# Gates travel with the scattered rows, and gathering transfers add into x

## What was changed

A scattered row grows from 128 to 132 floats. The last four hold the difference of the token's two gates, the second gate, and the numbers of its two experts. VectorE works out the gate of each row of a block from them and from the block's expert, and scales the block's outputs by it as it takes them out of PSUM. The gathering transfers add the rows to x themselves, for four tiles the first expert's rows and then the second's. VectorE no longer multiplies and adds; it waits for a tile's two transfers and takes its statistics.

```diff
+ROW = D + 4
...
-        zero_e = sb("zero_e", [P, E * TG])
+        zero_e = sb("zero_e", [P, ROW])
...
-        slots_in = [nc.dram_tensor(f"slots_in{g}", (NBS[g] * SW, D), F32, kind="Internal").ap() for g in range(GR)]
+        slots_in = [nc.dram_tensor(f"slots_in{g}", (NBS[g] * SW, ROW), F32, kind="Internal").ap() for g in range(GR)]
...
                         pool.indirect_dma_start(out=slots_in[g], out_offset=bass.IndirectOffsetOnAxis(ap=pos[:, k, t:t + 1], axis=0),
-                                                in_=z_all[:, t, :], in_offset=None).then_inc(s[f"b_sc{g}"], 16)
+                                                in_=z_row[:, t, :], in_offset=None).then_inc(s[f"b_sc{g}"], 16)
...
-                for m in range(2 * GT[g]):
-                    k, t = m % 2, tiles0 + m // 2
-                    if g == 0:
-                        if m >= RING:
-                            pool.wait_ge(s["b_add"], m - RING + 1)
-                        to, done = yg[:, m % RING, :], gathered[m % RING]
-                    else:
-                        to, done = y_last[:, m, :], last_in[m // 2]
-                    pool.indirect_dma_start(out=to, out_offset=None, in_=slots_out[g],
-                                            in_offset=bass.IndirectOffsetOnAxis(ap=pos[:, k, t:t + 1], axis=0)).then_inc(done, 16)
+                for i in range(0, GT[g], CT):
+                    for k in range(2):
+                        for j in range(i, i + CT):
+                            t = tiles0 + j
+                            if k == 1:
+                                pool.wait_ge(added[j], 32 * g + 16)
+                            pool.indirect_dma_start(out=x[:, t, :], out_offset=None, in_=slots_out[g],
+                                                    in_offset=bass.IndirectOffsetOnAxis(ap=pos[:, k, t:t + 1], axis=0),
+                                                    compute_op=ALU.add).then_inc(added[j], 16)
...
-                ch.done(dve.tensor_scalar(part[:, :, tiles], part[:, :, tiles], tg[:, 2:3], 0.5, ALU.mult, ALU.mult))
+                ch.link(dve.tensor_scalar(part[:, :, tiles], part[:, :, tiles], tg[:, 2:3], 0.5, ALU.mult, ALU.mult))
+                ch.done(dve.tensor_tensor(z_row[:, tiles, D], part[:, 0, tiles], part[:, 1, tiles], ALU.subtract))
+                ch.done(dve.tensor_copy(z_row[:, tiles, D + 1], part[:, 1, tiles]))
+                ch.done(dve.tensor_copy(z_row[:, tiles, D + 2], pick[:, 0, tiles]))
+                ch.done(dve.tensor_copy(z_row[:, tiles, D + 3], pick[:, 1, tiles]))
...
-                ch.link(dve.tensor_scalar(expert[:, NB0[g]:NB0[g] + nb], expertf[:, 0:nb], float(E - 1), None, ALU.min))
+                ch.link(dve.tensor_scalar(expertf[:, blocks], expertf[:, blocks], float(E - 1), None, ALU.min))
+                ch.done(dve.tensor_copy(expert[:, blocks], expertf[0:1, blocks]))
...
-                dve.tensor_copy(y_row[:, r, :, :], bank[2 + r % 2][:, 0:SW].rearrange("p (t d) -> p t d", d=D))\
-                    .then_inc(s["b_yr"], 1)
+                for t in range(SW // P):
+                    ins = dve.tensor_scalar(y_row[:, r, t, :], bank[2 + r % 2][:, t * D:(t + 1) * D], row_gate[:, r, t:t + 1], None,
+                                            ALU.mult)
+                ins.then_inc(s["b_yr"], 1)
+
+            def gates_of(n):
+
+                r = n % DEEP
+                dve.wait_ge(got_x[r], nth(n, r))
+                ch.link(dve.scalar_tensor_tensor(row_gate[:, r, :], x_row[:, r, :, D + 2], expertf[:, n:n + 1], x_row[:, r, :, D],
+                                                 ALU.is_equal, ALU.mult))
+                ch.link(dve.tensor_tensor(row_gate[:, r, :], row_gate[:, r, :], x_row[:, r, :, D + 1], ALU.add))
...
-            def combine(t):
-
-                for m in (2 * t, 2 * t + 1):
-                    i = m - 2 * GT[0]
-                    if i < 0:
-                        dve.wait_ge(gathered[m % RING], 16 * (m // RING + 1))
-                    else:
-                        dve.wait_ge(last_in[i // 2], 32)
-                    wait(dve, s["b_add"], m)
-                    rows = yg[:, m % RING, :] if i < 0 else y_last[:, i, :]
-                    dve.scalar_tensor_tensor(x[:, t, :], rows, part[:, m % 2, t:t + 1], x[:, t, :],
-                                             ALU.mult, ALU.add).then_inc(s["b_add"], 1)
-                dve.wait_ge(s["b_add"], 2 * t + 2)
-                tile_stats(t, 1)
+            def added_stats(tiles):
+
+                for t in tiles:
+                    dve.wait_ge(added[t % TG], 32 * (t // TG + 1))
+                    tile_stats(t, 1)
 
             def block_work(n):
 
                 if n + 1 < NALL:
+                    gates_of(n + 1)
                     silu_product(n + 1)
...
             for c in range(HC):
                 c_add(c)
-                combine(first + c)
             layer_norm(4, slice(0, HT))
...
-            combine(first + 4)
-            combine(first + 5)
+            added_stats(range(HT, HT + 4))
             shifted(0)
-            combine(first + 6)
+            added_stats(range(HT + 4, HT + 6))
             gated_tokens(0)
-            combine(first + 7)
+            added_stats(range(HT + 6, HT + 8))
             rows_in(0)
             for i in range(CAP // 8):
                 eight_best(i)
-                if i in (1, 3, 5):
-                    combine(first + 8 + i // 2)
             numbers()
-            combine(first + 11)
...
                 if 2 <= b < 6:
-                    combine(first + 10 + b)
-                if b == 5:
+                    added_stats(range(HT + 4 + 2 * b, HT + 6 + 2 * b))
+                if b == 6:
                     layer_norm(3, slice(HT, T))
```

More of the change, by code:

```diff
@@ L62 @@
 ROUTED = EARLIER + LATES
-RING = 8
 CAP = 2 * N // E
@@ L138, in build @@
         all16 = sb("all16", [P, P], BF16)
-        block_start = sb("block_start", [1, NB])
+        block_start = sb("block_start", [P, NB])
         eps = sb("eps", [P, 1])
@@ L195, in build @@
         cnt_i = sb("cnt_i", [P, 2, E], I32)
-        zero_e = sb("zero_e", [P, E * TG])
+        zero_e = sb("zero_e", [P, ROW])
         posf = sb("posf", [P, 2, T])
         pos = sb("pos", [P, 2, T], U32)
-        starts = sb("starts", [1, NB, E])
-        expertf = sb("expertf", [1, NB])
+        starts = sb("starts", [P, NB, E])
+        expertf = sb("expertf", [P, NALL])
+        row_gate = sb("row_gate", [P, DEEP, TPB])
         expert = sb("expert", [1, NALL], U32)
@@ L214, in build @@
         area_h = sb("area_h", [P, 4096])
-        area_z = sb("area_z", [P, 4096])
+        area_z = sb("area_z", [P, T * ROW])
         area_m = sb("area_m", [P, 3072])
@@ L230, in build @@
         wb = area_w[:, 0:4096].rearrange("p (r w) -> p r w", r=DEEP)
-        x_row = area_w[:, 4096:5120].rearrange("p (r t d) -> p r t d", r=DEEP, d=D)
-        y_row = area_w[:, 5120:6144].rearrange("p (r t d) -> p r t d", r=DEEP, d=D)
-        xt = area_w[:, 6144:6656].rearrange("p (u n) -> p u n", u=2)
+        x_row = area_w[:, 4096:5152].rearrange("p (r t d) -> p r t d", r=DEEP, d=ROW)
+        y_row = area_w[:, 5152:6176].rearrange("p (r t d) -> p r t d", r=DEEP, d=D)
+        xt = area_w[:, 6176:6688].rearrange("p (u n) -> p u n", u=2)
         one_hot = area_w[:, 4096:5120].bitcast(F16).rearrange("p (u k n) -> p u k n", u=2, k=FC)
@@ L236, in build @@
         gated = area_w[:, 6144:8192].rearrange("p (u k n) -> p u k n", u=2, k=FC)
-        yg = area_k[:, 3072:4096].rearrange("p (r d) -> p r d", d=D)
         taken = [area[:, 0:4096].rearrange("p (e b s) -> p e b s", e=E, s=CAP) for area in (area_k, area_w)]
@@ L242, in build @@
         hid0 = area_h[:, 0:2 * FC * SW].rearrange("p (u f n) -> p u f n", u=2, f=FC)
-        zt2 = [area_w[:, o:o + 2 * CW].rearrange("p (u n) -> p u n", u=2) for o in (0, 6656)]
+        zt2 = [area_w[:, o:o + 2 * CW].rearrange("p (u n) -> p u n", u=2) for o in (0, 6688)]
         zt2d = [area[:, o:o + 2 * CW].rearrange("p (u n) -> p u n", u=2) for area, o in ((area_h, 0), (area_w, 3072))]
@@ L249, in build @@
             + [area_w[0:S, 3072 + CW * (c % 2):3072 + CW * (c % 2 + 1)] for c in range(HC)]
-        y_last = area_w[:, 0:2 * HT * D].rearrange("p (m d) -> p m d", d=D)
         z_last = area_w[:, 0:HT * D].rearrange("p (t d) -> p t d", d=D)
-        z_all = area_z[:, :].rearrange("p (t d) -> p t d", d=D)
-        yt = [area[:, :].rearrange("p (b e s) -> p b e s", b=HB, e=E) for area in (area_z, area_k)]
+        z_row = area_z[:, :].rearrange("p (t d) -> p t d", d=ROW)
+        z_all = z_row[:, :, 0:D]
+        yt = [area[:, 0:4096].rearrange("p (b e s) -> p b e s", b=HB, e=E) for area in (area_z, area_k)]
         cell = area_m[:, 0:T * S].rearrange("p (t s) -> p t s", s=S)
@@ L275, in build @@
             r_z k_zd k_za p_z p_again ln4_in ln3_in ln2_in r_tz r_zt r_lg r_d r_exp
-            b_hot b_rank b_read b_pos xs_clear b_sc0 b_sc1 b_tx b_xt b_up b_tanh b_act b_y b_yr b_add
```

(42 more changed lines are left out.)

## The program it belongs to

```python
def _L0_ffn_ref(x, Wg, W1, W2):
    h = x.reshape(-1, d)
    logits = h @ Wg.T
    scores, idx = jax.lax.top_k(logits, 2)
    scores = jax.nn.softmax(scores.astype(jnp.float32), axis=-1).astype(x.dtype)
    up = jnp.einsum('nd,edf->enf', h, W1)
    act = jax.nn.silu(up)
    out = jnp.einsum('enf,efd->ned', act, W2)
    sel = jnp.take_along_axis(out, idx[:, :, None], axis=1)
    y = jnp.sum(scores[:, :, None] * sel, axis=1)
    return y.reshape(b, t, d)
...
x = x + jnp.tanh(g_xattn[0]) * _L0_xattn_ref(_layernorm(x, axis=-1), ...)
x = x + jnp.tanh(g_ffn[0]) * _L0_ffn_ref(_layernorm(x, axis=-1), L0_ffn_Wg, L0_ffn_W1, L0_ffn_W2)
x = x + jnp.tanh(g_xattn[1]) * _L1_xattn_ref(_layernorm(x, axis=-1), ctx_1024, ctx_1024, ...)
x = x + jnp.tanh(g_ffn[1]) * _L1_ffn_ref(_layernorm(x, axis=-1), L1_ffn_gate_w, L1_ffn_w1, L1_ffn_w2)
```

## Where the time went without the edit

| What | Value |
|---|---|
| median of 3 runs | 662.36 us |
| profiled execution, its own time | 666.63 us |
| span of the profiled execution | 664.8 us |
| TensorE matmul busy | 532.5 us, 80% |
| VectorE busy | 391.8 us, 59% |
| ScalarE busy | 237.5 us, 36% |
| GpSimd busy | 231.5 us, 35% |
| gate multiply-adds, L1533, in all | 64, of about 0.35 us each |
| tile statistics, L1521, mean | 289 ns |
| gathering transfers, L494, issue of one | about 0.95 us; landing 2.4 / 2.9 / 6.9 us after issue (min / median / max) |

### One profiled run, no edit

The page is one execution under the profiler, slowest core; times in us unless marked ns, Lnnn a source line. Parts: engine busy times, 40 slices in busy tenths (PEclk is TensorE's granted clock), DMA queues, the critical chain, the costliest instruction groups (busy, mean ns, idle before and its releaser), DMA issues.

```text
span 664.8 us, 10475 instructions
## 1 busy us (share of the span) xinstructions
PE 532.5 (80%) x3644; PEld 383.4 (58%) x3644; DVE 391.8 (59%) x1100; ACT 237.5 (36%) x424; POOL 231.5 (35%) x279
## 2 busy tenths in 40 slices
PE   4068885658879999989999972435997988999997
PEld 3025443525448999979998962322464534455576
DVE  5937886578845664424776358588245397122366
ACT  0035553125513333333333442114663436423311
POOL 2599986037704037704764057500000003000000
PEclk9569997559969999989999995558999899999999
DMA  7950000001153578858886371100000000000011
GB/s 209 296 173 1 2 1 1 0 17 52 54 166 118 169 222 261 255 171 239 256 268 194 115 301 52 40 0 1 0 1 0 2 0 0 9 9 16 17 32 48
DMA packets 60811, 62.63 MB, mean 94 GB/s; under 512 B 6243, under 2 KB 52323, under 8 KB 60515
## 3 DMA queue, kind: packets, MB, share of 16 engines
q1 hardware_dynamic: 56674, 53.71, 26.5%
q0 software_dynamic: 4096, 8.40, 4.1%
HBM read 43.74 MB, written 18.35 MB: 93 GB/s over the span
## 4 chain that ended last, share of the span: by engine, by line
PE 61%; DVE 22%; POOL 5%; issue 5%; ACT 3%; DMA 3%; SPq 1%; DVEq 0%; POOLq 0%; ACTq 0%
PE bank L1007 8%; PE big L997 7%; PE bank L1183 7%; PE big L1168 7%; PE low L1204 5%; POOL slots_in L461 4%; PE big L843 3%; PE bank L862 3%; PE bank L866 2%; PE low L819 2%; PE low L1155 2%; PE low L791 2%; PE bank L873 2%; DVE x L1533 1%; PE bank L804 1%
## 5 line engine op out<-in xcount | busy, mean ns | idle before, releaser
L1428 DVE SCALAR_TENSOR_TENSOR area_h<-area_h,big 128x1024 f32<-128x1024 f32 x46 | 56.1, 1220 | 67.3 <-ACT area_h L612 66.5
L1007 PE MATMUL bank<-area_w,area_h 128*128 128x128 f32 x736 | 90.6, 277 | 0.8 <-DVE area_h L1428 0.8
L997 PE MATMUL big<-area_w 128*128 128x256 f32 x368 | 90.0, 389 | 1.2 <-ACT area_w L608 1.2
L461 POOL DMA_INDIRECT slots_in<-area_z,pos x64 | 61.6, 962 | 77.6 <-DVE pos L1502 58.7
L612 ACT ACTIVATE area_h<-big 128x1024 f32<-128x1024 f32 x46 | 47.1, 1024 | 114.3 <-PE big L997 114.3
L1007 PEld LDWEIGHTS bank<-area_w,area_h 128*128 128x128 f32 x736 | 86.5, 193 | 1.0 <-DVE area_h L1428 1.0
L997 PEld LDWEIGHTS big<-area_w 128*128 128x128 f32 x368 | 68.3, 196 | 9.6 <-ACT area_w L608 1.8
L1183 PE MATMUL bank<-area_h,w_down 128*128 128x512 f32 x128 | 60.6, 609 | 0.0
L710 ACT ACTIVATE area_h<-big 128x512 f32<-128x512 f32 x64 | 38.0, 597 | 57.3 <-PE big L1168 57.1
L478 POOL TENSOR_SCALAR z<-x,rstd,shift 128x128 f32<-128x128 f32 x16 | 8.1, 516 | 125.8 <-DVEq L1697 87.4
L1380 DVE TENSOR_REDUCE neg_max<-low 128x16 bf16<-128x1024 f32 x32 | 39.1, 1221 | 14.4 <-PE low L819 14.4
(11 more groups left out here) (246 smaller groups left out, 970.5 us busy)
## 6 DMA issues: line engine op xcount, KB each, us to landing
area_w<-in_w SPq DMA_DIRECT2D x46, 512.0 KB, 3.8
slots_in<-zero_e SPq DMA_DIRECT2D x2, 2944.0 KB, 15.2
area_w<-slots_in SPq DMA_DIRECT2D x46, 128.0 KB, 3.8
slots_out<-area_w SPq DMA_DIRECT2D x46, 128.0 KB, 3.7
x<-in_x SPq DMA_DIRECT2D x8, 256.0 KB, 5.0
w_up<-in_w_up SPq DMA_DIRECT2D x1, 2048.0 KB, 7.9
w_down<-in_w_down SPq DMA_DIRECT2D x1, 2048.0 KB, 13.1
out<-x SPq DMA_DIRECT2D x16, 128.0 KB, 1.8
```

The costliest lines, as they stand in the source:

```text
L461: pool.indirect_dma_start(out=slots_in[g], out_offset=bass.IndirectOffsetOnAxis(ap=pos[:, k, t:t + 1], axis=0), in_=z_all[:, t, :], in_off ...
L997: ins = mm(big[u][:, f * SW:(f + 1) * SW], wb[:, r, f * P:(f + 1) * P], xt[:, u, :], start=True, stop=True)
L1007: ins = mm(bank[2 + u][:, t * D:(t + 1) * D], hid0[:, u, f, t * P:(t + 1) * P], wb[:, r, F + f * D:F + (f + 1) * D], start=(f == 0), stop= ...
L1428: dve.scalar_tensor_tensor(hid0[:, u, :, :], hid0[:, u, :, :], 1.0, big[u][:, :].rearrange("p (f n) -> p f n", f=FC), ALU.add, ALU.mult).t ...
```

## On the chip

The edit cost 1.8% of the run time.

The changed kernel takes 675.32 us (median of 4 runs, 670.01 to 679.53) against 662.97 us of the kernel before in the same comparison: a ratio of 1.0178, 95% interval 1.0098 to 1.0258. It is slower by 9 to 12 us.

What follows compares the result with a forecast made beforehand. TensorE was taken to set the pace through the expert blocks and VectorE after them. From 662.4 us, 11 us came off and 4 us were added, giving about 655 us, 8 times in 10 between 646 and 668.

Steps and rivals of the forecast that it cites:

- What the change takes off VectorE after the blocks: After the expert blocks: combined tiles' multiply-adds and waits go, 4.2 us between chunks, 4.6 beside the search, 2 in marking.
- What routing and gates add: Six small VectorE operations per routing, two before every block: 2 us in the second routing, 1 us in the first.
- What the adding transfers cost: In the gathers, with DMA engines already loaded (share 0.77), reading x as well costs perhaps 1 us.
- The strongest way to the other side: Gathers: second passes wait for slow first landings, stalling VectorE and TensorE in the blocks; about 687 us; slower by over 1%: 0.17.

## Afterwards

### Why the prediction was wrong

The forecast was 655 us, 646 to 668; it was 675.3 and 673.5 us. The main cause: a gathering transfer that adds takes GpSimd 1.55 us to issue instead of 0.95, back to back, so the first gather of 32 ends 13 us later, VectorE waits for it between blocks and TensorE waits 10.1 us for VectorE. The second gather, as slow, is issued until 64.5 us after the next attention's first maximum in place of 40.6, and costs the stage behind the blocks about 6 us. With the add alone taken out of the transfers, so that their rows overwrite x, and everything else of the change kept, the kernel took 657.5 us, 16 us less.

- **What the change takes off VectorE after the blocks, about 11 us.** Right in mechanism and near in size. The kernel with gates but with VectorE's adds has a ratio of 1.0068, the one with neither adds on VectorE nor adding transfers 0.9889: a difference of 0.0179, 11.9 us of 663. The second ratio is known to 0.0074 only, and by the medians the difference is 8.7 us (666.20 - 657.49). In the traces the stage fell from 82.9 to 72.9 us. That the sum came so near is in part luck, as two slips of about a microsecond each go opposite ways. It counts the statistics of the four tiles beside the search for the best eight as gone (0.29 us each), but they only move into the marking loop. And it leaves out two tiles that the kernel before combined within the routing, in its chain of waits from 422.58 and from 424.42 us.
- **What routing and gates add, 3 us.** Near in size: gates alone cost 4.5 us by the ratio and 3.0 us by the medians. The cause that it names, the later second routing, is borne out in part only. The second scatter's last transfer landed 4.39 us after its issue began instead of 2.21 (2.8 to 5.0 us in the other kernels with gates), and the blocks' load waited for it; but with gates alone the blocks took just 1.4 us longer in the trace (186.7 against 185.3 us). Where the rest is spent is open. The two small VectorE operations before a block (0.21 and 0.17 us) fit into its idle time.
- **What the adding transfers cost, 1 us, because reading x loads the DMA engines.** This is the step that failed, by its mechanism and its size. Their cost is 0.0245 of 663 us (1.0134 - 0.9889), 16 us, and in the blocks it is not the DMA engines' load: with every transfer still adding, but its result asked for five blocks later, TensorE no longer waited for VectorE's product and the kernel took 667.2 us. The cost there is GpSimd's issue time, which the forecast took as unchanged. At 1.85 us from issue to issue two transfers of a tile take 3.7 us, where VectorE's statistics ask for three tiles in two blocks, about 2.5 us a tile; at 1.25 us it had been just enough. That sum could have been made from the kernel before, had the issue time been put in question.
- **The strongest way to the other side.** Its outcome, VectorE stalled inside the block loop and a second gather that ends after it is needed, is what happened. Its cause, a second pass that waits for the landing of the first, was wrong for the first gather, where no pass waited. In the second it occurred once, for 4.8 us, at the head of the chain of waits that runs through that gather, so it has a part in the 6 us there; how much is issue time and how much this wait was not tried apart. The median landing over both gathers, 3.6 us against 2.9 in the kernel before, is not the add's: with the add taken out it was 3.7 us (4.2 us against 4.7 with it in the first gather alone). At 687 us this way was also too large.

The two parts can be placed. In the traces the blocks take 13.6 us more than in the kernel before (198.9 against 185.3) and the stage behind them 4.5 us less (79.2 against 83.7): 9.1 us net, against the 9 to 12 us measured. Of the 16 us that the adds cost, the first gather has 10 to 13 (the changed kernel less that with the add only in the second gather, 0.0155; add only in the first less no add, 0.0197) and the second 3 to 6.

The Trainium skill, DMA: Bandwidth & Descriptors, section "SWDGE vs HWDGE vs iDMA", says that for transfers issued from GpSimd its own cores compute the descriptors in software, and that accumulating is open to that path alone. The traces agree as far as they reach: the software queue moved 8.53 MB in 11,264 packets with the adds and in 4,096 without, while the issue went from 0.95 to 1.55 us. That more descriptors are what takes GpSimd longer is only argued. The Trainium skill, same page, section "Rules for kernel authors", asks that an accumulate wait for the semaphore of an earlier transfer to the same bytes. The change does so by passes of four tiles, and its trace shows one wait of 4.8 us for that order; no run here left the wait out.

Open: in the profiled executions the first block begins 2 to 4 us earlier in every kernel with gates than in the kernel before. A large part of that is TensorE's clock in one execution: from 192 to 196 us it was granted 0.50, its 1.2 GHz level, in the kernel before, against 0.81 with gates alone and 0.92 in the changed kernel, and the first block's first eight matmuls took 3.78 us in place of 1.99 and 2.00. That execution of the kernel before, at 666.63 us, was itself longer than its median; whether the change has a part in when the clock rises was not tried.

### What to carry to other kernels

Work that is moved from an engine into a transfer is paid by the engine that issues the transfer: multiply its issue time by the number of transfers and set the pace against that of whoever consumes them. A wait for a transfer that stands in an engine's program between two links of the critical loop costs the loop every delay of the transfer; placed five blocks later it cost TensorE no such wait there, though the work behind the statistics then ended 2.6 us later. In the block stage GpSimd's issue, not the DMA engines, was the limit: look at the gaps between issues (0.30 us, no wait) before blaming bandwidth.

### What the hardware showed that was not expected

- An indirect gather of 128 rows of 512 bytes into SBUF takes GpSimd 0.94 us to issue when it copies and 1.55 us when it adds. It is 1.55 us both where the DMA engines' share is 0.75 and where it is 0.30, so it does not come from their load.
- An adding transfer went in more packets. Over 64 transfers the queue had 7,168 packets more (11,264 - 4,096), which is 112 more for each; with the adds in one gather only it had 7,680.
- The first transfer of the second gather, beside two loads of 2,048 KB, lands late, and later still when it adds: the longest landing was 11.2 to 11.7 us in the four kernels whose second gather adds, and 6.8 to 7.7 us in the others. With both gathers adding, the transfers issued later in it landed in about 3.2 us.
- Clearing the tables took longer to land than the bytes explain: 15.2 us for 2,944 KB in rows of 512 bytes, 25.6 us for 3,036 KB in rows of 528. It lies early in the kernel, and no wait for it shows in the trace.
